# Two attention blocks in one fused kernel: when the second batch's values, the last matches and a bias addition are computed

## The chip, the cores and the metric

The kernel runs on one core of one Trainium2 chip. The metric is the device time of one execution, in microseconds (us). The engines of the core that matter here are TensorE (PE, matrix products and transposes), VectorE (DVE), ScalarE (ACT), GpSimd (POOL) and the queue of SyncE (SP), which issues most transfers. Each works through its own instructions in order and waits on semaphores that the others raise.

## The reference, cut to what matters

Two layers act on `x` of 2 x 1024 tokens by 256 columns, with a context of 2 x 77 rows. Each layer is a gated cross attention and then a gated mixture of eight experts:

```
x = x + tanh(g_xattn[0]) * attention0(layernorm(x), ctx)      # k, v from ctx @ W_qkv, 16 heads of 16, softmax over 77 rows,
                                                              # then x @ W_proj + b_proj
x = x + tanh(g_ffn[0])   * experts0(layernorm(x))
x = x + tanh(g_xattn[1]) * attention1(layernorm(x), ctx)      # idx = argmax of q . ctx per token; the keys and values are those
                                                              # of the context rows so chosen, so that a row counts as often as chosen
x = x + tanh(g_ffn[1])   * experts1(layernorm(x))
```

In attention 1 only the number of times that each context row was chosen enters. The kernel therefore finds each token's best row (a match), adds up how often each row was chosen (a tally), multiplies the values by these counts and masks the rows that were never chosen.

## The kernel before, in words

The tokens lie in 16 tiles of 128, taken in 8 pairs before the attention loop and one by one in it. Tiles 0 to 7 belong to batch 0, tiles 8 to 15 to batch 1. The order on every engine is written out by hand; the semaphores carry the rest.

**Before the loop.** For each pair p, DVE takes mean and variance (`measure`, L937 and L940), POOL makes the reciprocal root (`rstd`, L434 and L435), DVE normalises (`norm`, L949), PE transposes (`turn`, L1603), ACT copies the result out of PSUM (`keep_x_t`, L690), PE multiplies by the query weights (`queries`, L1613) and ACT copies the queries out (`keep_q`, L695). PE runs `turn(p)` ahead of `queries(p - 1)`.

**In attention 0** PE computes the values of batch 0 after `turn(1)` and those of batch 1 after `turn(4)` (`values`, L1589, 40 matmuls each). DVE masks them into their place (`build_values`, L974 to L978): those of batch 0 after `norm(2)`, those of batch 1 after `norm(5)`, ahead of `measure(7)` and `norm(6)`. POOL adds the projection's bias to all of `X` in four instructions of four tiles (L451). Each waits for the norms of its own two pairs; all four stand behind the last `rstd` in POOL's order, so that the first three find their norms done. The addition of the attention's output to tile t (`add_attended`, L1073) waits for the part of the bias addition that holds t.

**In attention 1** PE matches pair p two pairs behind its transposition (`match`, L1630). Two pairs share a PSUM bank: 2, 5, 2 and 7 for the four groups of two pairs. DVE reads a group's best rows (`find_best`, L989 to L995) and adds them into the counts (`add_best`, L1002 and L1004); after the two groups of batch 0, `spread(0)` (L1012) lays the counts out, PE tallies them (`tally(0)`, L1640 and L1642) behind `match(5)`, DVE makes the mask and the values of batch 0 (`count(0)`, L1019 to L1022, and `build_values(0)`). `find_best(2)` stands ahead of `count(0)` in DVE's order, `find_best(3)` behind the first tile's softmax work.

**The loop.** For tile i PE computes the scores (`scores`, L1664, and L1672 in attention 1) into PSUM banks 0 to 3. They hold one tile, so `scores(i)` waits until DVE has read those of tile i - 1. DVE takes maxima and differences (`soften`, L1057 and L1062), ACT the exponentials (L730). In the next pass PE transposes the probabilities (`turn_p`, L1690, in three parts whose results go to banks 4 and 5 in turn), ACT copies them (L723), PE multiplies by the values (`attend`, L1708, into bank 6), DVE divides (`divide`, L1085 and L1087), PE transposes the quotient (`turn_o`, L1724, bank 7) and projects it (`project`, L1731, bank 7). The first scores of attention 0 wait for the values of both batches; the first scores of attention 1 wait for the mask and values of batch 0, for all queries and for the third `find_best`.

The banks of `values` in attention 0 are those of the scores, which is why both batches' values have to be gone before the first scores:

```
            if L and b:
                return 7, 1
            return (2 if f else 0), 1
```

Of the kernel before, what the change touches and what calls it, by code (L numbers as in the profile page):

```python
# [99 lines left out]
def program(nc, x, ctx, g_xattn, g_ffn, wqkv0, wproj0, bproj0, gate0, w1, b1, w2, b2,  # L100
            wq1, wkv1, wc1, gate1, wg1, wu1, wd1, swg, swu, swd, sgw, out):
    with ExitStack() as stack:
# [324 lines left out]
        def pool_layer(pool, L, own):  # L427
# [16 lines left out]
                rstd(p + 1, 2 * (p % 2), 2)  # L444
            if L == 0:
                pool.wait_ge(U["bproj_ready"], 2)
                for g in range(4):

                    pool.wait_ge(a["ln_done"], 2 * g + 2)
                    xg = Xt[:, 4 * g:4 * g + 4]  # L450
                    nc.gpsimd.tensor_tensor(xg, xg, bproj[:, None, :].to_broadcast([P, 4, D]),  # L451
                                            ALU.add).then_inc(a["xb_added"], 1)
# [198 lines left out]
        def v_banks(L, b, f):  # L651


            if L and b:
                return 7, 1
            return (2 if f else 0), 1

        def part_col(L, b, f):
# [6 lines left out]

        def match_bank(n):

            return (2, 5, 2, 7)[n]

        def act_attention(act, L):  # L670
            a, r = A[L], R[L]
# [251 lines left out]
        def dve_attention(dve, L, own, route_first=None):  # L923
# [105 lines left out]
            for p in range(NPAIR):  # L1029
                if p + 1 < NPAIR:  # L1030
                    measure(p + 1)
                norm(p)
                if p == 1:
                    build_keys(0)
                    build_keys(1)
                if L == 0 and p in (2, 5):
                    build_values(p // 4)
                if L and p == 5:
                    find_best(0)
                    add_best(0)  # L1040
            if L:
                find_best(1)
                add_best(1)
                spread(0)
                find_best(2)
                count(0)
                build_values(0)
                add_best(2)

            def soften(i):  # L1050

# [38 lines left out]
            for i in range(NT + 1):  # L1090
                if i < NT:
                    soften(i)
                if L == 0 and i in (HALF_T + 4, HALF_T + 5, HALF_T + 6, NT):
                    route_first(i - HALF_T - 4)
                if 2 <= i <= NT + 1:
                    add_attended(i - 2)
                if L and i == 4:
                    dve.wait_ge(a["o_ready"], i)
                    count(1)
                if 1 <= i <= NT:  # L1100
                    divide(i - 1)
                if L and i == 0:
                    find_best(3)
                if L and i == 1:
                    add_best(3)
                if L and i == 2:
                    spread(1)
                if L and i == 4:
                    build_values(1)
                if L == 0 and i == NT - 1:  # L1110
                    route_first(3)
                if L == 0 and i == NT:
                    route_first(5)
# [450 lines left out]
        def pe_attention(pe, L):  # L1564
# [53 lines left out]
            def match(p):  # L1618

                b, n = p // (NPAIR // 2), p // 2  # L1620
                pe.wait_ge(a["q_copied"], p + 1)
                if p % 2 == 0:
                    if n == 2:
                        pe.wait_ge(a["s77_used"], 1)
                    if n == 1:
                        pe.wait_ge(a["k_built"], 2)
                for q in range(2):
                    at = (2 * (p % 2) + q) * NK
                    for f in range(2):
                        last = nc.tensor.matmul(PS[:, match_bank(n), at:at + NK],  # L1630
                                                QF[1][p][:, f, q * P:(q + 1) * P], CT[:, f, b * NK:(b + 1) * NK],
                                                start=f == 0, stop=f == 1)
                last.then_inc(a["s77"], 1)
# [11 lines left out]
            def scores(i):  # L1645

                b = i // NTB
                pe.wait_ge(a["k_built"], b + 1)
                if L:
                    pe.wait_ge(a["cnt_bias"], b + 1)  # L1650
                if i == 0:
                    if L == 0:
                        pe.wait_ge(U["late_loaded"], 32)
                    pe.wait_ge(a["v_built"], 1 if L else 4)
                    pe.wait_ge(a["q_copied"], NPAIR)
                    if L:
                        pe.wait_ge(a["s77_used"], 3)
                pe.wait_ge(a["q_copied"], i // 2 + 1)
                for f in range(2):
                    for t in range(4):  # L1660
                        if f == t == 0:
                            reach(pe, a["s_used"], 2 * i)
                        r32 = slice(32 * t, 32 * t + 32)
                        last = nc.tensor.matmul(PS[:, t, f * 2 * NK:(f + 1) * 2 * NK],  # L1664
                                                QF[L][i // 2][r32, f, i % 2 * P:(i % 2 + 1) * P],
                                                K[r32, b, 0 if L else f, 2 * t * NK:2 * (t + 1) * NK],
                                                start=True, stop=not L)
                        if f and not L:
                            last.then_inc(a["s_ready"], 1)
                    for t in range(4 if L else 0):  # L1670

                        last = nc.tensor.matmul(PS[:, t, f * 2 * NK:(f + 1) * 2 * NK], onesb[32 * t:32 * t + 1],  # L1672
                                                used[32 * t:32 * t + 1, b, 0:2].rearrange("p h m -> p (h m)"),
                                                start=False, stop=True)
                        if f:
                            last.then_inc(a["s_ready"], 1)

            def turn_p(i, n):

                pe.wait_ge(a["exp_done"], 2 * i + (1 if n == 0 else 2))  # L1680
                reach(pe, a["p_copied"], 3 * i + n - 1)
                if n == 0:

                    reach(pe, U["lg_set"], L * NBATCH + min((i + 1) // 4 - 1, NBATCH - 1))
                    if L == 0 and i == HALF_T + 6:
                        pe.wait_ge(r["sums_read"], 1)
# [100 lines left out]
            for p in range(NPAIR + 2):  # L1787
                if p < NPAIR:
                    turn(p)
                if L == 0 and p == 1:  # L1790
                    values(0)
                if 1 <= p <= NPAIR:
                    queries(p - 1)
                if L and p >= 2:
                    match(p - 2)
                if L == 0 and p == 4:
                    values(1)
                if L and p == 7:
                    tally(0)

            for i in range(NT + 1):
                if i < NT:
                    scores(i)
                if 1 <= i <= NT:
                    turn_p(i - 1, 0)
                    turn_p(i - 1, 1)
# [272 lines left out]
```

## Time and profile before

| | before |
|---|---|
| median of 3 runs | 837.27 us (835.0 to 844.13) |
| the profiled execution, its own time | 840.49 us |
| its span, first to last instruction | 838.5 us |
| mean granted TensorE clock in it | 0.974 of full |
| busy share PE / DVE / ACT / POOL | 95% / 43% / 40% / 47% |

The busy shares are means over the whole span, in which the two expert stages take the most time. The lines that the change touches run in two short stretches: about the first 75 us of the span and about 455 to 525 us. A table of the profile by slices of time, which also lists the TensorE clock granted, shows PE busy for 5 to 9 tenths of the first three slices of 21 us, and one slice of the second attention's start at 8 tenths. An idle time printed in brackets behind a row is that of its engine just before the row, with what ended it.

### The profile page before, as it was taken

To read this page: it belongs to the slowest core of one execution; us is meant where nothing else is said; L and a number is where in the kernel's file an instruction comes from. 1 tells how busy PE (TensorE), PEld (TensorE's weight loads), DVE (VectorE), ACT (ScalarE), POOL (GpSimd) and SP (SyncE) were. 2 spreads that over 40 slices of the span, in tenths; PEclk is the share of its full clock that TensorE was granted. 3 is DMA by queue.
4 is the path that set the end of the run, shared out by engine and by line. 5 is a ranking of instruction groups with operands and counts; after the bars stand their busy time and mean duration, and the time that the engine had idled before them with its cause. 6 is when DMAs were issued, how large, how long until landed. Compare 5 with 4: busy or idle time off the path is not lost.

```text
span 838.5 us, 16185 instructions
## 1 busy us (share of the span) xinstructions
PE 794.1 (95%) x5509; PEld 684.5 (82%) x5510; DVE 362.6 (43%) x937; ACT 333.2 (40%) x885; POOL 394.7 (47%) x482
## 2 busy tenths in 40 slices
PE   5789998799999999999998889999999999999997
PEld 5679997689999999999997878999677777777774
DVE  5547878555111111111111878877484222222227
ACT  2336665343333333333333335656442333333331
POOL 5411112566777777777752301111104666666610
PEclk9969999699999999999999989999999999999999
DMA  7900114555877777777753940100101222212228
GB/s 228 339 2 21 45 52 143 167 144 158 220 208 207 207 205 207 203 192 194 190 140 82 382 129 13 44 28 27 39 20 33 64 62 65 63 60 65 74 86 265
DMA packets 60133, 106.35 MB, mean 127 GB/s; under 512 B 9292, under 2 KB 49823, under 8 KB 55079
## 3 DMA queue, kind: packets, MB, share of 16 engines
q0 software_dynamic: 21312, 66.55, 29.5%
q1 hardware_dynamic: 38039, 38.79, 14.3%
q8 instruction: 39, 0.64, 0.3%
q10 hardware_dynamic: 720, 0.17, 0.1%
q14 instruction: 23, 0.19, 0.1%
HBM read 86.82 MB, written 18.67 MB: 126 GB/s over the span
## 4 chain that ended last, share of the span: by engine, by line
PE 85%; DVE 7%; DMA 4%; issue 2%; ACT 1%; POOL 0%; SPq 0%; DVEq 0%; POOLq 0%; ACTq 0%
PE PS L1877 17%; PE PS L1886 16%; PE PS L1961 14%; PE PS L1980 7%; PE PS L1708 7%; PE PS L1690 5%; PE PS L1731 4%; PE PS L1664 3%; PE PS L1613 3%; DMA arena<-parts 2%; PE PS L1971 2%; PE PS L1952 1%; DMA X<-in_x_dram 1%; PE PS L1589 1%; PE PS L1866 1%
## 5 line engine op out<-in xcount | busy, mean ns | idle before, releaser
L821 ACT ACTIVATE arena<-PS,arena 128x128 f32<-128x128 f32 x312 | 88.9, 368 | 177.2 <-PE PS L1877 177.1
L1877 PEld LDWEIGHTS PS<-arena,W 128*128 128x128 f32 x1248 | 147.5, 194 | 4.5 <-ACT arena L809 2.5
L1877 PE MATMUL PS<-arena,W 128*128 128x128 f32 x1248 | 148.3, 278 | 1.9 <-ACT arena L809 1.8
L1961 PE MATMUL PS<-W 128*128 (+1 forms) x440 | 148.6, 460 | 0.9 <-ACT W L849 0.9
L1886 PE MATMUL PS<-W,arena 128*128 x624 | 141.2, 379 | 0.7 <-DVE arena L1455 0.7
L1886 PEld LDWEIGHTS PS<-W,arena 128*128 128x128 f32 x624 | 115.9, 191 | 15.2 <-issue 1.1
L434 POOL TENSOR_SCALAR small<-small 128x1 f32<-128x1 f32 (+1 forms) x48 | 10.5, 219 | 219.5 <-DVE small L1078 182.3
L1455 DVE TENSOR_TENSOR arena<-PS,AW 128x256 f32<-128x256 f32 x39 | 16.6, 425 | 210.3 <-PE PS L1886 198.7
L1961 PEld LDWEIGHTS PS<-W 128*128 128x128 f32 x440 | 78.7, 190 | 28.2 <-ACT W L849 1.4
L457 POOL DMA_INDIRECT share<-shares,row_of x78 | 73.8, 946 | 25.6 <-issue 23.3
L1708 PEld LDWEIGHTS PS<-W,arena 128*128 128x128 f32 (+1 forms) x640 | 82.4, 198 | 1.6
L1980 PE MATMUL PS<-W 128*128 (+1 forms) x330 | 80.7, 380 | 0.7 <-ACT W L858 0.6
L1708 PE MATMUL PS<-W,arena 128*128 128x51 f32 (+3 forms) x640 | 80.2, 275 | 0.0
L483 POOL DMA_INDIRECT sums<-arena,row_of x39 | 64.1, 1645 | 31.6 <-DVE arena L1457 25.7
L723 ACT ACTIVATE arena<-PS 128x512 f32<-128x512 f32 (+1 forms) x96 | 47.3, 525 | 68.0 <-PE PS L1690 65.7
L1487 DVE TENSOR_TENSOR W<-PS,W 128x352 f32<-128x352 f32 x55 | 28.8, 524 | 101.5 <-PE PS L1961 98.2
L867 ACT ACTIVATE W<-PS 128x352 f32<-128x352 f32 x55 | 25.5, 463 | 109.9 <-PE PS L1961 109.8
L1980 PEld LDWEIGHTS PS<-W 128*128 128x128 f32 x330 | 58.6, 191 | 7.1 <-ACT W L858 1.2
L503 POOL DMA_INDIRECT W<-rows,row_of x39 | 37.9, 971 | 45.9 <-DVE row_of L1147 34.3
L510 POOL DMA_INDIRECT parts<-W,row_of x39 | 39.0, 999 | 37.2 <-DVE W L1505 32.6
L1057 DVE TENSOR_REDUCE small<-PS 128x8 f32<-128x616 f32 x64 | 48.1, 793 | 10.8 <-PE PS L1664 9.6
L1690 PE MATMUL PS<-ident,arena 128*128 128x128 f32 (+1 forms) x320 | 50.8, 293 | 1.2 <-ACT arena L764 0.8
(297 smaller groups left out, 1126.8 us busy)
## 6 DMA issues: line engine op xcount, KB each, us to landing
W<-in_L_ffn_w_dram SPq DMA_DIRECT2D x8, 1024.0 KB, 11.8
rows<-XN SPq DMA_DIRECT2D x32, 128.0 KB, 1.7
arena<-parts SPq DMA_DIRECT2D x16, 256.0 KB, 4.1
W<-in_L_ffn_w_gate_dram SPq DMA_DIRECT2D x8, 352.0 KB, 6.5
W<-in_L_ffn_w_up_dram SPq DMA_DIRECT2D x8, 352.0 KB, 6.7
X<-in_x_dram SPq DMA_DIRECT2D x4, 512.0 KB, 9.8
sums<-X SPq DMA_DIRECT2D x4, 512.0 KB, 3.0
X<-sums SPq DMA_DIRECT2D x4, 512.0 KB, 6.3
```

The costliest lines, as they stand in the source:

```text
L457: pool.indirect_dma_start(share[:, i:i + 1], None, shares[1 if L else 0 if i < FIRST else 2], bass.IndirectOffsetOnAxis(ap=row_of[:, 2, i: ...
L483: pool.indirect_dma_start(sums, bass.IndirectOffsetOnAxis(ap=row_of[:, 1, i:i + 1], axis=0), FB["Y"][:, i % 2], None, compute_op=ALU.add). ...
L510: pool.indirect_dma_start(parts, bass.IndirectOffsetOnAxis(ap=row_of[:, 1, j:j + 1], axis=0), FS["Y"][:, j % 4], None).then_inc(e[f"y_stor ...
L723: nc.scalar.activation(to, PS[0:w, 4 + (3 * i + n) % 2, 0:c * P].rearrange("p (c q) -> p c q", c=c), ACT.Copy).then_inc(a["p_copied"], 1)
L821: last = nc.scalar.activation(FB["HT"][:, u, 4 * s + c], PS[:, 2 * u + s, c * P:(c + 1) * P], ACT.Gelu, bias=BC[:, u, 4 * s + c:4 * s + c ...
L1057: last = own.mark(nc.vector.tensor_reduce(MX[:, 8 * n:8 * n + 8].rearrange("p (t g) -> p t g", t=2), PS[:, 2 * n:2 * n + 2, 0:4 * NK].rear ...
L1690: last = nc.tensor.transpose(PS[0:w, 4 + (3 * i + n) % 2, c * P:(c + 1) * P], s[:, f * HK + j * P:f * HK + j * P + w], ident[:])
L1708: last = nc.tensor.matmul(PS[:, 6, (f * HH + h0) * VW:(f * HH + h1) * VW], PT[0:ROWS[j], f, j], V[0:ROWS[j], b, 0 if L else f, j, h0:h1].r ...
L1877: last = nc.tensor.matmul(PS[:, 2 * u + s, c * P:(c + 1) * P], W1S[q][:, k, (4 * s + c) * P:(4 * s + c + 1) * P], FB["XT"][:, u, k], start ...
L1886: last = nc.tensor.matmul(PS[:, 6, 0:D], FB["HT"][:, u, c], W0b[:, bass.ds(ex * W0E + c * D, D)], start=c == 0, stop=c == FC0 - 1)
L1961: last = nc.tensor.matmul(PS[:, 2 * u + s, 0:F1], FS["XT"][:, u, k], W1a[:, bass.ds(ex * WG1 + (s * KC + k) * F1, F1)], start=k == 0, stop ...
L1980: last = nc.tensor.matmul(PS[:, 6, 0:D], FS["HT"][0:w, i % 2, c], W1b[0:w, bass.ds(ex * WD1 + c * D, D)], start=c == 0, stop=c == 2)
```

## The change

- **Attention 0, values of batch 1.** PE computes them behind `scores(0)` instead of after `turn(4)`, into banks 7, 6 and 5. DVE places them behind `soften(0)` instead of after `norm(5)`. `scores(0)` waits for the values of batch 0 alone; `turn_p(0, 1)`, the first user of bank 5 in the loop, waits for those of batch 1.
- **Attention 0, bias.** All four POOL additions wait for all eight norms.
- **Attention 1, matches.** The third group of matches goes to bank 5 instead of bank 2 and waits for the second `find_best` instead of the first. `tally(0)` stands ahead of `match(5)`, and `scores(0)` ahead of `match(6)` and `match(7)`. `scores(0)` waits for seven copied query pairs and one `find_best`, instead of eight and three. On DVE, `find_best(2)` goes behind `soften(0)`, `add_best(2)` and `find_best(3)` behind `soften(1)` and `divide(0)`, `add_best(3)` one pass later, `spread(1)` one pass later. `turn_p(0, 1)` waits for the third `find_best`. `turn_o(0)` waits for the fourth, as before.

```diff
             if L == 0:
                 pool.wait_ge(U["bproj_ready"], 2)
+                pool.wait_ge(a["ln_done"], NPAIR)
                 for g in range(4):
-                    pool.wait_ge(a["ln_done"], 2 * g + 2)
...
             if L and b:
                 return 7, 1
+            if b:
+                return (6 if f else 7), 5
             return (2 if f else 0), 1
...
-            return (2, 5, 2, 7)[n]
+            return (2, 5, 5, 7)[n]
...
-                if L == 0 and p in (2, 5):
-                    build_values(p // 4)
+                if L == 0 and p == 2:
+                    build_values(0)
...
                 spread(0)
-                find_best(2)
                 count(0)
                 build_values(0)
-                add_best(2)
...
                 if 1 <= i <= NT:
                     divide(i - 1)
+                if L == 0 and i == 0:
+                    build_values(1)
                 if L and i == 0:
+                    find_best(2)
+                if L and i == 1:
+                    add_best(2)
                     find_best(3)
-                if L and i == 1:
+                if L and i == 2:
                     add_best(3)
-                if L and i == 2:
+                if L and i == 3:
                     spread(1)
...
                     if n == 2:
-                        pe.wait_ge(a["s77_used"], 1)
+                        pe.wait_ge(a["s77_used"], 2)
...
-                    pe.wait_ge(a["v_built"], 1 if L else 4)
-                    pe.wait_ge(a["q_copied"], NPAIR)
+                    pe.wait_ge(a["v_built"], nh)
+                    pe.wait_ge(a["q_copied"], NPAIR - 1 if L else NPAIR)
                     if L:
-                        pe.wait_ge(a["s77_used"], 3)
+                        pe.wait_ge(a["s77_used"], 1)
...
+                if L and i == 0 and n == 1:
+                    pe.wait_ge(a["s77_used"], 3)
+                if L == 0 and i == 0 and n == 1:
+                    pe.wait_ge(a["v_built"], 4)
...
+                if L and p == 7:
+                    tally(0)
+                if L and p == NPAIR:
+                    scores(0)
                 if L and p >= 2:
                     match(p - 2)
-                if L == 0 and p == 4:
-                    values(1)
-                if L and p == 7:
-                    tally(0)
             for i in range(NT + 1):
-                if i < NT:
+                if i < NT and not (L and i == 0):
                     scores(i)
+                if L == 0 and i == 0:
+                    values(1)
```

## Rows read from the trace of the kernel before

**Rows 1.** Busy time by stretch, attention 0: length; busy by engine; granted clock; DMA share, GB/s
```profile
26.67:46.75 20.08, 14.73 (x85) 12.57 (x85) 8.18 (x14) 5.00 (x9) 10.24 (x6) 0.92 0.80 256
46.75:58.75 12.00, 8.77 (x62) 7.87 (x62) 6.02 (x8) 4.18 (x7) 0.00 (x0) 0.64 0.01 1
58.75:66.36 7.61, 7.61 (x53) 7.14 (x52) 4.48 (x8) 3.06 (x6) 0.00 (x0) 0.67 0.00 0
66.36:71.90 5.54, 5.42 (x53) 4.90 (x53) 4.58 (x10) 3.44 (x7) 1.07 (x3) 1.00 0.09 27
```

**Rows 2.** Chain of waits, 20 to 52 us: start, length, engine, output, line
```profile
24.67 0.44 PE PS L1603 x4
25.11 1.73 PE PS L1613 x8
26.84 4.46 PE PS L1589 x40
...
35.47 4.79 DVE XN L949 x2
...
45.91 0.61 ACT W L695
...
46.75 0.86 PE PS L1664 x16
```

**Rows 3.** Timeline of DVE, attention 0: start, length, line, operation, idle before
```profile
24.85 0.71 DVE L949 TENSOR_SCALAR XN<-X,small 128x256 f32<-128x256 f32 x2
31.32 0.69 DVE L974 TENSOR_TENSOR W<-PS,maskv 128x512 f32<-128x512 f32 x1 [5.76 <-PE PS L1589]
...
33.10 0.74 DVE L937 BATCH_NORM_STATS2 small<-X 128x6 f32<-128x256 f32 x2
...
49.13 1.50 DVE L1062 TENSOR_TENSOR arena<-PS,small 128x616 f32<-128x616 f32 x2
```

**Rows 4.** Timeline of POOL, the bias additions
```profile
35.41 9.35 POOL L451 TENSOR_TENSOR X<-X,W 128x1024 f32<-128x1024 f32 x4
```

**Rows 5.** Timeline of PE, attention 0, the second tile's scores
```profile
50.78 1.41 PE L1664 MATMUL PS<-W 32*128 32x154 f32 x16 [3.22 <-DVE arena L1062]
```

**Rows 6.** Timeline of PE, attention 1: last matches, tally, first scores, first quotient
```profile
482.54 1.01 PE L1630 MATMUL PS<-CT,W 128*128 128x77 f32 x8
...
487.48 0.42 PE L1642 MATMUL PS<-SQ,XN 128*128 128x77 f32 x2
...
489.51 1.01 PE L1630 MATMUL PS<-CT,XN 128*128 128x77 f32 x8
...
491.54 0.54 PE L1664 MATMUL PS<-W 32*128 32x154 f32 x8
...
495.82 0.90 PE L1664 MATMUL PS<-W 32*128 32x154 f32 x8 [3.29 <-DVE arena L1062]
...
504.36 0.38 PE L1724 MATMUL PS<-ident,arena 128*128 128x128 f32 x2
```

**Rows 7.** Timeline of DVE, attention 1: matches read, counts, first two softmax steps
```profile
482.65 0.23 DVE L992 FIND_INDEX8 W<-W,PS 128x8 uint32<-128x77 f32 x1
...
483.13 1.31 DVE L1004 SCALAR_TENSOR_TENSOR SQ<-iota,W,SQ 128x77 f32<-128x77 f32 x4
...
489.09 0.16 DVE L1019 COPY small<-PS 128x5 f32<-128x5 f32 x1
...
491.25 0.25 DVE L1002 TENSOR_SCALAR SQ<-iota,W 128x77 f32<-128x77 f32 x1
...
495.59 0.67 DVE L989 MAX8 W<-PS 128x8 f32<-128x77 f32 x4
...
497.67 1.50 DVE L1057 TENSOR_REDUCE small<-PS 128x8 f32<-128x616 f32 x2
```

**Rows 8.** Busy time by stretch, attention 1, columns as in the first group
```profile
491.54:495.82 4.28, 0.99 (x25) 0.76 (x25) 4.05 (x9) 0.89 (x3) 0.00 (x0) 0.77 0.10 32
495.82:502.51 6.69, 6.69 (x54) 5.92 (x54) 4.57 (x17) 3.36 (x6) 0.00 (x0) 0.64 0.01 2
```

More of the change, by code:

```diff
@@ L1793, in pe_attention @@
                     queries(p - 1)
+                if L and p == 7:
+                    tally(0)
+                if L and p == NPAIR:
+                    scores(0)
                 if L and p >= 2:
                     match(p - 2)
-                if L == 0 and p == 4:
+            for i in range(NT + 1):
+                if i < NT and not (L and i == 0):
+                    scores(i)
+                if L == 0 and i == 0:
                     values(1)
-                if L and p == 7:
-                    tally(0)
-            for i in range(NT + 1):
-                if i < NT:
-                    scores(i)
                 if 1 <= i <= NT:
```

## The prediction

> **What bounds the kernel now.** I read the table of busy time by stretch first, then the chain of waits through the first attention's start, then the timelines of DVE, POOL and PE there, and the same for the second attention. In the first attention's start, 26.67 to 46.75, PE is busy 14.73 of 20.08 us; to 58.75 it is busy 8.77 of 12.00 us, at 0.64 of the clock; a whole pass costs 7.61 us at 0.67 and 5.54 us at full clock [rows 1]. So PE, the bound of the loop, both idles and runs slowly there. The chain shows why: 40 matmuls of `values(1)` (4.46 us) stand between the query pairs, later comes a `norm` of 4.79 us [rows 2]. That norm's two instructions took 0.71 us at 24.85 [rows 3]; the slow ones run beside POOL's bias additions, four of 2.34 us from 35.41 on [rows 4]. DVE had also waited 5.76 us for `values(1)` before it could go on to the last two norms [rows 3]. Then PE waits 3.22 us between the first two tiles' scores [rows 5] for DVE's softmax work of 3.0 us (47.61 to 50.63) [rows 2, 3]. In the second attention PE is busy without a break until the first scores; then it waits 3.29 us [rows 6], and the clock is low for part of the 6.69 us after that [rows 8].
>
> **First attention, up to the first scores.** Nothing changes until `queries(3)` ends at 26.84 [rows 2]. DVE loses `build_values(1)`: `measure(7)` stood at 33.10 and can start at 24.85 + 0.71 = 25.56 [rows 3]. From `measure(7)` to the last norm it took 35.47 - 33.10 = 2.37 us [rows 2, 3], so that norm starts at 27.9 and, with POOL's additions held back behind it, takes 0.7: 28.6. PE is slower than that: a turn and a queries cost 0.44 + 1.73 = 2.17 [rows 2]. Three of these (pairs 5, 6, 7) and the last 1.73 lead from 26.84 to 35.1, without a wait. From the end of the queries to the scores it is 46.75 - 45.91 = 0.84 [rows 2], so `scores(0)` starts at 35.9: **10.8 us earlier**.
>
> **First attention, the moved work.** `scores(0)` takes 0.86, `values(1)` its 4.46 [rows 2] and ends at 41.3. DVE's `soften(0)` lies under it (36.8 to 39.8), so `scores(1)` follows `values(1)` at once. DVE's `build_values(1)` costs 33.10 - 31.32 = 1.8 [rows 3] and ends at 43.1; `turn_p(0, 1)` waits for it, behind scores and a first part of transposes of about 1.3 together, so some 0.5 us of PE's time are lost there, with the rest of tile 0 queued behind. DVE's `soften(1)` stands behind `build_values(1)`: 43.1 + 3.0 = 46.1, and `scores(2)` cannot start before that, so I take 46.2. It was 58.75: **12.5 us**. Without that cover, `values(1)` would cost its 4.46 again, less the 3.22 us of wait it fills.
>
> **First attention, the clock.** The pass from 58.75 took 7.61 us because of the low clock and the next one 5.54 [rows 1]. PE's waits are now 0.8 and 0.5 us instead of the ones above, so I take full clock: 2.1 us more, **14.6 in all**.
>
> **First attention, POOL.** The four additions start at 28.6 and end at 38.0. The first is wanted by `add_attended(0)` at about 51, so their lateness costs nothing. The last runs beside `soften(0)`. No row shows such a softmax instruction beside a long POOL one. Below, it costs nothing; a gain is excluded, since the addition takes nothing from DVE's list. Above, it is held as the norm was, until the addition ends: 38.0 - 36.8 = 1.2 us. Even then `soften(0)` ends at 41.0, under `values(1)`. I take nothing. POOL's next duty (L434) comes with the first `add_attended`, so no work is late behind the new wait.
>
> **Second attention.** `match(4)` now waits for the second `find_best`, whose last instruction ends at 482.88 [rows 7]; PE was there at 482.54 [rows 6], so the turn, the queries and the tally behind it come 0.4 us late. `tally(0)` overtakes a match, and `match(6)` and `match(7)`, 491.54 - 489.51 = 2.0 us [rows 6], go behind `scores(0)`. It starts at 491.54 - 2.0 + 0.4 = 489.9, if its mask and values are ready: the tally ended at 487.90 [rows 6] and ends at 487.45 now, 0.4 late and a match of 0.85 early; DVE takes 491.25 - 489.09 = 2.2 [rows 7] behind it: 489.7, just in time. `scores(1)` follows 4.28 us behind `scores(0)` because of `soften(0)` [rows 8]: 494.2 instead of 495.82. So **1.6 us** are won to there. The two matches now fill half of PE's wait, whose rest is 1.6 us.
>
> Then DVE gives some back. A `find_best` costs 497.67 - 495.59 = 2.1, an `add_best` 1.3 [rows 7]. The third `find_best` takes the place of the fourth, so `soften(1)` starts 1.6 earlier, at 496.0, and ends at 499.1. Behind it come `divide(0)` (0.7, by the two instructions of like size in [rows 3]), `add_best(2)` and the fourth `find_best`: 503.2. `turn_o(0)` waits for that, with the rest of tile 1 queued behind it on PE; it was at 504.36 [rows 6]. The gain is **1.2 us** with a full clock. With the clock as low as before, tile 0 ends 6.69 us [rows 8] behind `scores(1)`, at 500.9, and `turn_o(0)` comes at 500.9 + 0.7 + 1.3 + 2.1 = 505.0: a loss of 0.6. Both ends go into the range; I take 1.2, since PE's wait is halved.
>
> **Sum.** 14.6 + 1.2 = 15.8 us. What follows either attention waits for its end and not for an hour of the clock: the large loads that still run in the first attention's start (256 GB/s in the mean to 46.75 [rows 1]) are wanted only by the experts. The profiled execution took 840.49 us (span 838.5): 824.7 by its own time. It lies 3.2 above the median of 837.27, so for the median I say **821.5**.
>
> **Rivals.** (1) *The clock still falls in the first attention.* For it: the start keeps short waits, and scores use only 32 rows of the array at a time. Against: PE is busy from 26.84 to 35.1 and through `values(1)`. Price: from `scores(1)` to `scores(2)` it was 58.75 - 50.78 = 8.0 [rows 1, 5] at low clock against 46.2 - 41.3 = 4.9 forecast, and the next pass loses the 2.1; 5.2 in all, and with it the 1.8 of the second attention: 828.5. Chance 0.10. The Trainium skill, "TensorE: Matmul & The Clock Gate", section "A second HAM failure mode: psum-queue depth-cycling", tells of a kernel whose brief idles between groups of matmuls, as it cycles through banks, made the clock swing between its levels; by that rule the time would be this rival's. Here the low stretches stand beside single waits of 3 us [rows 1, 5, 6, 8], which bears the rule out only in part.
>
> (2) *Only the second attention disappoints:* `turn_o(0)` at 505.0, as worked out. 837.27 - 14.6 + 0.6 = 823.3. Chance 0.12.
>
> (3) *The change does not free the norm:* it was slow from the transfers of that time and not from POOL. Then it takes 4.8 us from 27.9 to 32.7, `turn(7)` moves from 31.2 to 32.7, and 1.5 are lost: 823.0. Against: the norm at 24.85 was quick under the same transfers. Chance 0.02.
>
> (4) *Slower:* the clock stays low through the first attention's loop. In the 7.61 us pass at mean 0.67, 5.0 us were at half clock and 2.6 at full; the 5.0 did the work of 5.54 - 2.6 = 2.9, so a whole pass at half clock costs 5.54 x 5.0 / 2.9 = 9.6, 4.0 more. From four such passes on, the 15.8 are gone; slower by 1% (8.4 us) takes six: about 846. The longest such stretch here is about 14 us (0.36 x 12.00 / 0.5 = 8.6, and 5.0) [rows 1], so I give 0.02.
>
> **How the numbers follow.** The forecast has 0.74. A difference of about 1%, 8.4 us, is what a measurement of this kernel can tell from no change, so 828.9 is the border. Forecast and rivals (2) and (3) lie clear of it; rival (1) lies on it, and half of it, with scatter in all the others, gives 0.08 for no change; rival (4) gives 0.02. The range goes down to 817, since a quicker execution than the profiled one lies 2.3 below the median and the sum may miss a further 2, and up to 829, which holds rival (1).
>
> **What would show it.** `scores(0)` of attention 0 at 35.9, `scores(1)` at 41.3, `scores(2)` at 46.2, and the granted clock 1.00 through them; norms of 0.4 us each beside no POOL work; no idle over 1 us on PE there. In the second attention, `scores(0)` 1.6 us nearer to the load of `X` than before and a new wait of `turn_o(0)` on `find_best`. A clock of 0.5 behind 36 us, or softmax instructions of over 2 us beside POOL's, would prove me wrong.

## The result and the profile after

The changed kernel takes 830.06 us in the median of 11 runs (827.55 to 834.24), the kernel before 837.38 us (835.0 to 844.13, 11 runs). The ratio is 0.9892, with a 95% interval of 0.9868 to 0.9915 (the quotient of the two medians, 0.9913, lies inside it). It is faster, by about half of what was forecast (821.5). Its median lies 1.1 us above the upper end of the range; by the ratio it stands at 828.2 of the forecast's 837.27 us, just inside. The profiled execution took 830.06 us, its span is 828.1 us and the mean granted clock 0.983. The page by engine shows PE busy 95% of the span, DVE 43%, ACT 40%, POOL 48%, so the shares hardly moved.

**First attention.** Busy time by stretch, in the columns of [rows 1]: start and end, length, busy time of PE, PE's weight loads, DVE, ACT and POOL, granted clock, share and rate of the transfers. The stretches run from the last unchanged step to `scores(0)`, to `scores(2)`, and over two passes:

```profile
26.67:36.03 9.36, 8.48 (x45) 7.17 (x44) 1.35 (x4) 4.71 (x9) 8.18 (x6) 1.00 1.10 347
36.03:46.59 10.56, 9.83 (x103) 9.09 (x103) 7.79 (x14) 3.81 (x7) 2.02 (x1) 1.00 0.57 179
46.59:52.12 5.53, 5.41 (x53) 4.89 (x53) 4.48 (x8) 3.66 (x7) 0.00 (x0) 1.00 0.00 0
52.12:57.66 5.54, 5.41 (x53) 4.90 (x53) 4.58 (x10) 3.44 (x7) 1.07 (x3) 1.00 0.09 27
```

Against [rows 1], PE is busy nearly throughout and the clock is full in every stretch. The first pass after `scores(2)` costs 5.53 us as the second does; before it cost 7.61. The chain of waits (start, length, engine, output, line) shows what became of [rows 2]:

```profile
31.26 0.44 PE PS L1608 x4
31.69 3.47 PE PS L1618 x16
...
35.19 0.61 ACT W L697
...
36.03 0.81 PE PS L1669 x16
36.84 4.66 PE PS L1594 x40
```

`turn(7)` and the last queries (L1618) follow each other on PE; neither a `norm` nor `values` stands between. The values of batch 1 (L1594) come behind the first scores. The timeline of DVE (start, length, line, operation, idle before and its releaser) answers [rows 3]:

```profile
27.89 0.74 DVE L951 TENSOR_SCALAR XN<-X,small 128x256 f32<-128x256 f32 x2 [0.61 <-POOL small L435]
36.87 1.51 DVE L1057 TENSOR_REDUCE small<-PS 128x8 f32<-128x616 f32 x2 [8.25 <-PE PS L1669]
38.41 1.50 DVE L1062 TENSOR_TENSOR arena<-PS,small 128x616 f32<-128x616 f32 x2
41.52 0.69 DVE L976 TENSOR_TENSOR W<-PS,maskv 128x512 f32<-128x512 f32 x1 [1.60 <-PE PS L1594]
```

POOL's timeline, answering [rows 4]:

```profile
28.77 9.28 POOL L451 TENSOR_TENSOR X<-X,W 128x1024 f32<-128x1024 f32 x4 [0.92 <-DVE XN L951]
```

The last norm took 0.74 us for its two instructions, and the additions start behind it. They end at 38.05, beside the maxima of `soften(0)` (36.87 to 38.38), which took the same 1.51 us as everywhere else.

**Second attention.** Timeline of PE, first scores to the fourth tile's, answering [rows 6]:

```profile
475.87 0.54 PE L1669 MATMUL PS<-W 32*128 32x154 f32 x8
...
480.10 0.54 PE L1669 MATMUL PS<-W 32*128 32x154 f32 x8 [1.30 <-DVE arena L1062]
...
485.07 0.54 PE L1669 MATMUL PS<-W 32*128 32x154 f32 x8
...
488.95 0.44 PE L1733 MATMUL PS<-ident,arena 128*128 128x128 f32 x2 [1.87 <-DVE W L994]
...
495.03 0.89 PE L1669 MATMUL PS<-W 32*128 32x154 f32 x8
```

DVE there, answering [rows 7]. The fourth `find_best` begins with the second row; the third is its last search, which ends at 488.90 and releases PE:

```profile
481.88 1.50 DVE L1057 TENSOR_REDUCE small<-PS 128x8 f32<-128x616 f32 x2
...
487.12 0.68 DVE L991 MAX8 W<-PS 128x8 f32<-128x77 f32 x4 [0.17 <-DVE SQ L1006]
...
488.66 0.24 DVE L994 FIND_INDEX8 W<-W,PS 128x8 uint32<-128x77 f32 x1
```

And by stretch, `scores(1)` to `scores(2)`, then from `turn_o(0)` on, answering [rows 8]:

```profile
480.10:485.07 4.97, 4.77 (x55) 4.08 (x55) 4.58 (x18) 2.89 (x6) 0.00 (x0) 1.00 0.00 0
...
488.95:495.03 6.08, 6.08 (x28) 5.65 (x29) 4.25 (x8) 2.08 (x4) 0.23 (x2) 0.58 0.00 0
495.03:502.84 7.81, 7.81 (x61) 7.20 (x60) 5.58 (x12) 3.55 (x7) 0.82 (x2) 0.67 0.06 18
```

The 3.29 us wait ahead of `scores(1)` has become 1.30, and the clock is full behind it. But `turn_o(0)` now waits 1.87 us for the fourth `find_best`, because it writes into bank 7, where that group's matches lie. Within 1 us behind that wait the granted clock falls to half and stays there for 10.2 us: 2 x ((1 - 0.58) x 6.08 + (1 - 0.67) x 7.81) = 10.3 from these rows, 10.2 from a table by single microseconds.

**Where the time went.** I use three marks in the second attention: t0, its first statistics on the reloaded `X`; `turn_o(0)`; and `scores(7)`. In the profiled executions of before and after, t0 came at 460.26 and 445.95: the first attention, and what follows it unchanged, won 14.3 us. From t0 to `scores(7)` it took 72.93 and 76.12 us: the second attention lost 3.2. Of the 11.1 us left at `scores(7)` 10.4 remain at the end of the span; the last 0.7 I did not follow.

### The profile page after: what moved, and what is told of

Read it like the earlier page. It is cut to its first block, busy times and chain, and to the rows that moved or that the text cites. A ratio compares the mean times of both kernels' runs of the same rounds, so it can differ in the third digit from the quotient of the medians.

```text
span 828.1 us, 16185 instructions
## 1 busy us (share of the span) xinstructions
PE 790.0 (95%) x5509; PEld 680.4 (82%) x5510; DVE 358.7 (43%) x937; ACT 333.2 (40%) x885; POOL 394.3 (48%) x482
## 3 DMA queue, kind: packets, MB, share of 16 engines
q1 hardware_dynamic: 38039, 38.79, 14.3%
## 4 chain that ended last, share of the span: by engine, by line
PE 84%; DVE 7%; DMA 5%; issue 2%; ACT 1%; POOL 0%; SPq 0%; DVEq 0%; POOLq 0%; ACTq 0%
PE PS L1888 17%; PE PS L1897 16%; PE PS L1972 14%; PE PS L1991 7%; PE PS L1717 7%; PE PS L1699 4%; PE PS L1740 4%; PE PS L1618 3%; PE PS L1669 2%; DMA arena<-parts 2%; PE PS L1982 2%; PE PS L1963 1%; DMA X<-in_x_dram 1%; PE PS L1594 1%; PE PS L1877 1%
## 5 line engine op out<-in xcount | busy, mean ns | idle before, releaser
L1492 DVE TENSOR_TENSOR W<-PS,W 128x352 f32<-128x352 f32 x55 | 28.8, 524 | 101.1 <-PE PS L1972 97.8
L1699 PE MATMUL PS<-ident,arena 128*128 128x128 f32 (+1 forms) x320 | 48.9, 284 | 2.0 <-ACT arena L766 0.8
```

The lines of the kernel that those rows point to most:

```text
L1699: last = nc.tensor.transpose(PS[0:w, 4 + (3 * i + n) % 2, c * P:(c + 1) * P], s[:, f * HK + j * P:f * HK + j * P + w], ident[:])
```

## The experiments

The first theory, formed on the two traces: the first part of the change is worth what was forecast; in the second part the wait of `turn_o(0)` pulls the clock down, and that costs more than the part wins. Rivals: DVE's new order costs the time whatever the clock does; the second part is worth something and the first one less than the trace shows.

Each ratio is to the kernel before as run beside the experiment, with medians of 840.54 us (e1 to e4), 840.25 (e5 to e8) and 836.69 (e9 to e12). Totals of different groups therefore compare by their ratios alone. The intervals of e1, e3, e4, e6, e7 and e10 to e12 all overlap with that of the whole change, so what tells these kernels apart is the traces, one execution each.

The marks of all profiled executions, from the timelines of DVE (t0) and PE, with the time that the clock was at half from 18 to 74 us behind t0 (from tables by single microseconds). "Order" is that of the second attention.

| kernel | order | t0 | t0 to `turn_o(0)` | `turn_o(0)` to `scores(7)` | t0 to `scores(7)` | half clock |
|---|---|---|---|---|---|---|
| before | old | 460.26 | 44.10 | 28.83 | 72.93 | 6.8 |
| e1, e10, first part alone | old | 446.40, 448.10 | 44.18, 44.15 | 28.83, 28.83 | 73.01, 72.98 | 6.8, 6.8 |
| e5, e6, halves of the first part | old | 452.88, 448.64 | 44.17, 44.17 | 28.83, 28.88 | 73.00, 73.05 | 3.4, 3.4 |
| e11, first part, wait filled | old | 447.66 | 42.37 | 28.82 | 71.19 | 0 |
| after | new | 445.95 | 43.00 | 33.12 | 76.12 | 10.2 |
| e2, second part alone | new | 460.69 | 43.00 | 33.13 | 76.13 | 10.2 |
| e9, whole change again | new | 448.12 | 43.00 | 30.23 | 73.23 | 3.4 |
| e3, whole change, wait filled | new | 448.03 | 43.00 | 28.79 | 71.79 | 0 |
| e4, `turn_o(0)` later | new, moved | 447.65 | 43.00 | 28.78 | 71.78 | 0 |
| e7, `find_best` earlier | new, moved | 448.84 | 41.56 | 29.12 | 70.68 | 0 |
| e8, e12, both | new, moved | 447.89, 448.04 | 42.75, 47.38 | 28.41, 28.43 | 71.16, 75.81 | 0, 10.2 |

**e1, the first part alone.** The whole change, with the second attention put back:

```diff
-            return (2, 5, 5, 7)[n]
+            return (2, 5, 2, 7)[n]
...
                 spread(0)
+                find_best(2)
                 count(0)
                 build_values(0)
+                add_best(2)
...
-                if L and p == 7:
-                    tally(0)
-                if L and p == NPAIR:
-                    scores(0)
                 if L and p >= 2:
                     match(p - 2)
+                if L and p == 7:
+                    tally(0)
```

> Only the first attention's part of the change: values of batch 1 behind the first scores, bias additions behind all norms; the second attention is as before. Theory A (the second attention's new wait of turn_o(0) on find_best lets the clock fall, and that ate what the first attention won): the first attention's 14.2 us stay whole, 837.4 - 14.2 = 823.2 us, so some 6 us faster than the whole change. Theory C (the second attention's part is worth its forecast 1.2 us, and the missing gain was lost elsewhere): slower than the whole change by 1.2, 831.3 us.

827.16 us (826.28 to 828.42), ratio 0.9857 (0.9826 to 0.9888). `scores(0)` to `scores(3)` of the first attention stand at 36.07, 41.45, 46.62 and 52.15, within 0.04 us of the whole change's; t0 comes 13.9 us earlier than before. The second attention takes its old 73.0 us. Without its second part the change is not slower. The first theory expected it 6 us faster than the whole change; the ratios differ by 0.0035, or 2.9 us, and their intervals overlap.

**e2, the second part alone**, the rest of the diff on the kernel before:

```diff
                 if L and i == 0:
-                    find_best(3)
+                    find_best(2)
                 if L and i == 1:
-                    add_best(3)
+                    add_best(2)
+                    find_best(3)
```

> Only the second attention's part of the change. Theory A: slower than the kernel before by about 4 us, near 841 us, with a PE wait of 1.9 us ahead of turn_o(0) and a stretch of granted clock 0.5 right behind it. Theory C: 1.2 us faster than before, 836.2 us.

844.29 us (836.56 to 846.05), ratio 1.0029 (1.0 to 1.0057). At the marks of the table the trace repeats after's second attention to 0.01 us: `turn_o(0)` 43.00 us behind t0, half clock for 10.2 us, 76.13 in all. The second part alone wins nothing. By the second rival it would have won 1.2 us, which the interval excludes.

**e3, the whole change with PE kept at work through the new wait**, by 16 transposes of the identity matrix whose results nobody reads:

```diff
                 if L and i == 0:
+                    pe.wait_ge(a["o_done"], 1)
+                    for _ in range(16):
+                        nc.tensor.transpose(PS[:, 6, 304:304 + P], ident[:], ident[:])
                     pe.wait_ge(a["s77_used"], 4)
```

> The whole change, and 16 transposes of the identity whose results nobody reads put ahead of the wait of turn_o(0) on find_best, so that PE works while it waits; nothing else moves. Theory A (idle PE, then low clock): the granted clock stays 1.00 from the first to the fifth tile's scores of the second attention and the time falls by some 3 to 4 us against the whole change, to 826 to 827 us. Theory B (the loss is DVE's longer list, and the clock's fall costs nothing that DVE would not cost anyway): no change, 830 us; the added work is at most 1.8 us.

826.63 us (825.54 to 830.89), ratio 0.9859 (0.9822 to 0.9895). The timeline of PE around the wait:

```profile
488.99 1.91 PE L1729 MATMUL PS<-ident 128*128 128x128 f32 x16
491.03 0.44 PE L1736 MATMUL PS<-ident,arena 128*128 128x128 f32 x2
```

and the two stretches behind it:

```profile
491.03:494.65 3.62, 3.62 (x28) 3.47 (x29) 3.55 (x6) 1.72 (x4) 0.00 (x0) 1.00 0.00 0
494.65:500.58 5.93, 5.67 (x61) 5.07 (x61) 5.43 (x13) 3.40 (x8) 1.14 (x3) 1.00 0.08 25
```

`turn_o(0)` comes just as late, 43.00 us behind t0, because DVE's order is the same. But the 28 matmuls behind it take 3.62 us, against 6.08 in after, and the next stretch 5.93 against 7.81: 4.3 us less in all. So DVE's order is not what costs here; the clock is. The first rival falls.

**e4, useful work in the wait.** In the pass of tile 2, `turn_o(0)` goes behind the last part of `turn_p(1)` and the first half of `attend(1)`, and `project(0)` behind the second half:

```diff
+                late = L and i == 2
-                if 2 <= i <= NT + 1:
+                if 2 <= i <= NT + 1 and not late:
                     turn_o(i - 2)
...
                     attend(i - 1, 0)
+                if late:
+                    turn_o(0)
```

> The whole change, but in the second attention's third pass turn_o(0) goes behind turn_p(1, 2) and attend(1, 0), and project(0) behind attend(1, 1): useful work of 1.4 us in front of the wait. Theory A: PE's wait shrinks from 1.9 to about 0.5 us, the clock stays 1.00, scores(3) then waits for DVE's soften(2), some 7.1 us behind scores(2) instead of 10; 826 to 827 us. Theory B: 830 us, as the whole change.

826.44 us (824.88 to 829.76), ratio 0.9853 (0.9818 to 0.9888). The clock stays at 1.00 and the stretch takes 71.78 us, the length of e3.

**e7, the wait shortened at its source.** The fourth `find_best` gets an index tile of its own and goes ahead of `add_best(2)`, what follows it one pass later:

```diff
+        IDX3 = take(4)
...
                 if L and i == 1:
-                    add_best(2)
                     find_best(3)
                 if L and i == 2:
-                    add_best(3)
+                    add_best(2)
```

> The whole change, but the fourth find_best writes its indices to a place of its own and goes ahead of add_best(2); add_best(2), add_best(3), spread(1), tally(1), count(1) and build_values(1) each go one pass later. turn_o(0) then waits 0.5 us instead of 1.9. Theory A: the clock stays 1.00 in the second attention, 825 to 826 us, 4 to 5 us faster than the whole change. Theory B (DVE's list is the cost): its first passes hold 1.3 us less, so 1.3 us faster, 829 us, with the clock's fall still there.

826.94 us (825.18 to 831.13), ratio 0.985 (0.9806 to 0.9895). PE's timeline:

```profile
490.40 0.44 PE L1736 MATMUL PS<-ident,arena 128*128 128x128 f32 x2 [0.44 <-DVE W L995]
```

The wait is 0.44 us, the clock stays full, and 70.68 us is the shortest second attention of all.

**e8, both cures.** e7's order on DVE and e4's on PE.

> Both cures of the second attention together: the fourth find_best ahead of add_best(2) with indices of its own, and turn_o(0) behind attend(1, 0). Theory A: no PE wait over 0.5 us behind the second tile's scores, clock 1.00; from the first statistics of the second attention to the sixth tile's scores 58.5 to 59 us (60.8 before, 64.0 in the whole change, 59.6 with either way of filling the wait); 825 us. If DVE's whole list is the bound there, as long as with the filled wait: 59.6 us, 826.4 us.

825.98 us (825.44 to 826.39), ratio 0.9828 (0.9788 to 0.9868), the stretch 71.16 us. It is the lowest total of e5 to e8. Its interval touches that of the whole change and overlaps with that of the first part alone; e12, the same kernel again, does not bear a lead out.

**e5, the first part's bias edit alone**, on the kernel before:

```diff
                 pool.wait_ge(U["bproj_ready"], 2)
+                pool.wait_ge(a["ln_done"], NPAIR)
                 for g in range(4):
-                    pool.wait_ge(a["ln_done"], 2 * g + 2)
```

> The kernel before with one edit: all four bias additions wait for all eight norms. The last norm takes 0.7 us instead of 4.8, so turn(7) follows queries(5) at once and the first scores come 4.7 us earlier, at 42.0 instead of 46.75 (counted from the start of the span). The wait for soften(0) between the first two tiles' scores stays at 3.2 us and the clock falls in it as before: 4.7 us in all, ratio 0.994. If the clock should stay up there, up to 9 us, 0.989. Rival (the slow norm came from the transfers of that time): no change, 1.000, and the norm stays at 4.8.

834.61 us (831.12 to 835.61), ratio 0.9929 (0.99 to 0.9958). In this execution the values of batch 0, ahead of everything that changes, took 6.58 us instead of 4.61, and `build_values(1)` starts 2.26 us later than in [rows 3]. Less that, `scores(0)` stands at 44.35 - 2.26 = 42.1, 4.7 us earlier than before; the last norm took 0.74 us at 37.73. The 3.22 us wait ahead of `scores(1)` is still there, but the clock was low behind it for 3.4 us only:

```profile
48.38:54.23 5.85, 5.85 (x46) 5.35 (x46) 3.01 (x4) 3.36 (x6) 0.00 (x0) 0.71 0.01 3
54.23:59.77 5.54, 5.42 (x53) 4.90 (x52) 4.48 (x8) 3.17 (x6) 0.00 (x0) 1.00 0.00 0
```

The same two stretches took 7.97 and 7.61 us in before, where the clock was low for 13.6 us behind the same wait [rows 1, 5]: 4.2 us more, and none of it from the bias.

**e6, the values moved, the bias added as before:**

```diff
-                pool.wait_ge(a["ln_done"], NPAIR)
                 for g in range(4):
+                    pool.wait_ge(a["ln_done"], 2 * g + 2)
```

> The kernel before with the first attention's values moved behind the first scores, and the bias additions left where they were. The additions then start with the last norm at 27.9 and hold it 4.8 us, so turn(7) comes at 32.7 and the first scores at 37.6, 1.6 later than with both edits; the rest as there: 12.6 us faster than before in the first attention, ratio 0.985. If POOL's additions also hold soften(0), each of its four instructions grows to over 2 us, and scores(1) comes later than 5.4 us behind scores(0). Rival (the bias edit is worth the 4 us that the norm lost, whatever stands behind it): 4 us less than both edits.

831.07 us (828.99 to 831.49), ratio 0.9891 (0.9838 to 0.9945). The timelines of DVE

```profile
28.34 0.71 DVE L951 TENSOR_SCALAR XN<-X,small 128x256 f32<-128x256 f32 x2
29.66 4.79 DVE L951 TENSOR_SCALAR XN<-X,small 128x256 f32<-128x256 f32 x2 [0.61 <-POOL small L435]
```

and of POOL

```profile
29.60 9.37 POOL L451 TENSOR_TENSOR X<-X,W 128x1024 f32<-128x1024 f32 x4
```

show the held norm again, now at 29.66, beside POOL's additions; the norm just ahead of them took 0.71. `scores(0)` comes at 39.50, less 1.77 us of late start (by the norms) 37.7: 1.7 us later than with both edits. So the bias edit is worth 4.7 us alone and 1.7 once the values are moved. Rival (3) of the prediction, that transfers and not POOL held the norm, falls with e5 and e6.

**e9 and e10, the whole change and its first part again**, on one chip, together with e11 and e12.

> The whole change unaltered, beside the three kernels it is compared with, on one chip. Theory A: 4 us slower than the version with both cures, and 2 to 4 us slower than the first attention's part alone; ratio to the kernel before 0.989 again. Rival (the differences seen so far came from different chips and hours): all four within 1 us.

> Only the first attention's part, again, on the same chip as the whole change. Theory A: 3 us faster than the whole change, ratio 0.985 to 0.986. Rival: equal to it.

e9: 829.33 us (826.21 to 834.28), ratio 0.9895 (0.985 to 0.994). e10: 827.57 us (825.78 to 828.18), ratio 0.986 (0.982 to 0.9899). e9 has after's wait of 1.87 us ahead of `turn_o(0)`, at 491.12, but a shorter fall of the clock behind it:

```profile
491.12:496.41 5.29, 5.29 (x29) 4.89 (x29) 4.08 (x8) 2.08 (x4) 0.00 (x0) 0.68 0.00 0
496.41:502.13 5.72, 5.60 (x62) 5.04 (x61) 5.37 (x13) 3.51 (x7) 1.06 (x3) 1.00 0.07 23
```

3.4 us at half clock instead of 10.2, and the stretch takes 73.23 us instead of 76.12. The price of this wait is thus not a constant of the kernel: it was 4.3 us in two executions (after, e2) and 1.4 in one (e9), against e3. In the totals the whole change lies 1.8 us above e10 and 1.4 above e12, where 2 to 4 and 4 us were expected.

**e11, the first part alone with PE kept at work through the old wait** of 3.29 us ahead of `scores(1)`:

```diff
+                            if L and i == 1:
+                                for _ in range(26):
+                                    nc.tensor.transpose(PS[:, 4, 0:P], ident[:], ident[:])
                             reach(pe, a["s_used"], 2 * i)
```

> Only the first attention's part, with 26 transposes of the identity whose results nobody reads on PE while it waits for the first softmax step of the second attention, 3.3 us in the old order. The low clock behind that wait should go. If DVE's list is what bounds the first passes of the old order anyway, nothing is won: from the first statistics to the eighth tile's scores it stays at 73.0 us, and the time equals that of the first attention's part alone. If the low clock costs there what it costs in the whole change: 2 to 4 us faster.

826.77 us (825.48 to 827.26), ratio 0.9855 (0.9817 to 0.9894), against 0.986 for e10: the totals do not tell the two apart. The traces do. By stretch, `scores(0)` to `scores(1)` and on to `scores(2)`, in e10

```profile
479.38:483.66 4.28, 0.99 (x24) 0.76 (x25) 4.05 (x9) 0.89 (x3) 0.00 (x0) 0.78 0.02 6
483.66:490.40 6.74, 6.74 (x54) 5.97 (x54) 4.57 (x17) 3.36 (x6) 0.00 (x0) 0.63 0.01 2
```

and in e11

```profile
478.93:483.12 4.19, 3.98 (x50) 3.55 (x50) 3.96 (x8) 0.80 (x3) 0.00 (x0) 1.00 0.05 19
483.12:488.18 5.06, 4.58 (x54) 4.08 (x55) 4.76 (x18) 2.98 (x6) 0.00 (x0) 1.00 0.01 3
```

the second stretch falls from 6.74 to 5.06 us, and t0 to `scores(7)` from 72.98 to 71.19. So the old order, too, pays for its wait through the clock: 1.8 us. Up to this run I had taken that low clock to be free, because five traces of the old order had the same length, 72.93 to 73.05, with 3.4 or with 6.8 us of it. That was a coincidence: in the two with 3.4 us (e5, e6), `scores(0)` came 0.75 us later behind t0, about what the shorter fall saved. Their tables by single microseconds show why: the clock had fallen there already, for 3.4 us from about 5 us behind t0, ahead of what the table above counts. Before that fall PE had waited for norms only, 0.66 and 1.03 us in e5.

**e12, both cures again:**

> The whole change with both cures of the second attention (the fourth find_best ahead of add_best(2) with indices of its own, turn_o(0) behind attend(1, 0)), again, beside the whole change. Theory A: about 4 to 5 us faster than the whole change, ratio to the kernel before 0.983 to 0.985. Rival: no faster than the first attention's part alone, whose second attention takes 73.0 us from first statistics to the eighth tile's scores against 71.2 here; then 1.8 us less would have to be lost behind it.

827.9 us (825.25 to 830.93), ratio 0.9864 (0.9821 to 0.9907). Its timeline of PE at the second scores

```profile
482.95 0.54 PE L1672 MATMUL PS<-W 32*128 32x154 f32 x8 [1.30 <-DVE arena L1064]
```

is that of e8 (1.31 us of wait, at 482.04); yet here the clock fell behind it, and in e8 it did not. The two stretches from `scores(1)` on:

```profile
482.95:490.25 7.30, 7.29 (x55) 6.62 (x55) 4.58 (x17) 3.50 (x6) 0.00 (x0) 0.59 0.01 2
490.25:497.76 7.51, 7.51 (x62) 6.37 (x61) 5.40 (x19) 3.14 (x6) 0.00 (x0) 0.72 0.00 0
```

The same kernel took 71.16 and 75.81 us from t0 to `scores(7)`. Of these 4.65 us, 0.77 were lost ahead of `scores(0)`, behind the same early fall as in e5 and e6; from `scores(1)` to `scores(7)` it took 37.01 and 40.90 us. Behind the 1.30 us wait the clock fell in one of eight traces that have it (after, e2, e3, e4, e7, e8, e9, e12); behind the 1.87 us wait in all three that have it (after, e2, e9); behind the 3.29 us wait in all five. Where one of the two longer waits was filled with dummy transposes, it did not fall, in one execution each. e4, e7 and e8 look cured, and e12 shows that a remaining wait of 1.30 us can still be followed by a loss of 3.9 us.

Two limits remain. No run has the 1.87 us wait without the 1.30 us one 9 us ahead of it, so whether it would be enough alone is open. And the length of a wait does not decide by itself: all 14 traces have a wait of 1.74 or 1.75 us near the end of the first attention (PE's first instruction behind it is at 125.94 in after), and the clock fell within 3 us behind it only in e11 and e12.

**All runs together.** The record has the mean granted clock of every run of the experiments. Of the 17 runs of the whole change (after, e9) it is 0.973 to 0.990, and their times go from 826.2 to 834.3 us. Of the 12 runs of the first part alone (e1, e10) it is 0.984 or 0.985, and the times go from 825.8 to 828.4. Of the 12 with both cures (e8, e12), nine have 0.986 to 0.989 and 825.3 to 826.4 us, three have 0.979 or 0.980 and 829.7 to 830.9. So the whole change scatters with its clock where its first part does not, and both cures lose again in some runs.

## Why the prediction was right in the first attention and wrong in the second

**First attention: right, to 0.4 us.** Forecast and measured: last norm at 27.9 and 27.89, taking 0.7 and 0.74; `scores(0)` 35.9 and 36.03; `scores(1)` 41.3 and 41.41; wait of `turn_p(0, 1)` 0.5 and 0.73; `scores(2)` 46.2 and 46.59; clock 1.00 throughout. `scores(3)` stands 14.2 us earlier than before (66.36 to 52.12) [rows 1], where 14.6 was forecast. `soften(0)` beside POOL's last addition was bounded at 0 to 1.2 us of hold and taken at 0; it was 0. Rivals (1), (3) and (4) did not happen, and every mark that was to show them is absent.

**Second attention: right up to `turn_o(0)`, wrong behind it.** `turn_o(0)` was forecast at 503.2, which is 42.94 us behind t0; it came 43.00 behind, and 44.10 before: 1.1 us won, where the step says 1.2. The wait ahead of `scores(1)`, forecast at 1.6, was 1.30. What failed is the sentence that takes the gain on from there, "I take 1.2, since PE's wait is halved". The step weighed the clock behind `scores(1)` and bounded it by a loss of 0.6. It named the new wait of `turn_o(0)` and what is queued behind it, but gave that wait no effect on the clock. From `turn_o(0)` to `scores(7)` it took 28.8 us in e3, where the clock held, and 33.1 in after: 4.3 us lost, so that 1.1 won became 3.2 lost. e3 shows it, since it changes nothing else. Rival (2) named the right place, with a different mechanism and 1.8 us of price instead of 4.4.

There is more to it. The forecast compared with an old order whose clock was low, and counted the end of that as the change's gain. With the clock held in both, the old order takes 71.19 us (e11) and the new one 71.79 (e3): the reordering itself costs 0.6, because `turn_o(0)` comes at 42.37 in the first and at 43.00 in the second, behind the fourth `find_best`. In the old order that `find_best` had long been done. With it moved forward (e7) the new order takes 70.68, 0.5 less than e11.

**From the profiled execution to the median.** The second step that failed is "for the median I say 821.5". It takes the whole sum off a median that lies 3.2 us under the profiled execution. The profiled executions differ by 10.4 us, the medians by 7.3. The sum held two terms that belonged to that execution: the low clock of 13.6 us behind the first attention's 3.22 us wait, which is 2.1 us in `scores(1)` to `scores(2)` and 2.1 in the next pass. In e5 the same wait was followed by 3.4 us of it and both terms were gone. The clocks of the single runs bear out that the executions of the kernel before differ: of its 45 runs beside e1 to e12, 22 have a mean granted clock of 0.979 to 0.986 and took 833.5 to 839.2 us, 23 have 0.968 to 0.976 and took 839.0 to 848.6. The profiled execution, at 0.974, is of the second kind; seven of the 11 runs behind the median of 837.38 took the times of the first. That it is the fall behind the 3.22 us wait that the first kind lacks is argued, not shown: both traces with that start unchanged (before, e2) have the long fall.

The miss of 8.6 us is so made up: 0.3 up to t0, 4.4 in the second, 0.7 behind it, and 3.2 from taking the sum to the median. All four are on the same side.

**Rival (1)'s rule, in the other attention.** The rule quoted for it, from the Trainium skill, "TensorE: Matmul & The Clock Gate", section "A second HAM failure mode: psum-queue depth-cycling", says that brief idles of PE between groups of matmuls can make its clock swing between its levels. In the first attention of after, with waits of 0.88 and 0.73 us, the trace does not show this. In the second attention the clock falls behind 1.87 us (after, e2, e9) and once behind 1.30 us (e12), each time for one stretch behind a wait, not in a swing from group to group. I had weighed the clock's fall in the one place only.

## What to carry to other kernels

A wait of the bounding engine has two prices: its own length, and the clock behind it, which can be the larger one where PE is the bound (1.87 us of wait, 1.4 to 4.3 us behind it). When a change removes one wait of PE and adds a shorter one, cost the new one with the clock it may pull down, and fill it, with later work of the same engine or with dummy work. Compare with the old order after its own wait is filled, not as it stands: in the traces dummy work in the old wait was worth 1.8 us, and the reordering with its wait filled 1.2. Read the price from several executions, since one may lack the fall.

## What the runs showed of the hardware that I had not expected

- **The clock's fall varies between executions of one kernel.** The same wait, placed the same, was followed by 3.4 or 10.2 us at half clock (e9, after), by 3.4 or 13.6 (e5, before), by none or 10.2 (e8, e12). A profile of one execution shows one of these.
- **PE can run at about half its pace while 1.00 is recorded.** The first 40 matmuls of the values took 4.61 us in four executions (before, after, e1, e2) and 5.63 to 6.61 in the ten others; PE's timeline in after and in e9:

```profile
14.04 4.61 PE L1594 MATMUL PS<-AW,arena 128*128 128x128 f32 x40
```

```profile
14.53 6.14 PE L1594 MATMUL PS<-AW,arena 128*128 128x128 f32 x40
```

  In e9 PE's table by stretch (length, busy time with matmuls, granted clock, transfers) gives 11 matmuls for two microseconds there, against 20 in after, at a recorded 1.00:

```profile
14.00:16.00 2.00, 2.00 (x11) 1.00 0.07 24
```

  What decides it the runs do not show; it moves all that follows by 1 to 2 us, and may be part of why the totals of e3 to e12 differ less than their second attentions.
- **POOL's long additions hold some DVE instructions and not others.** A normalisation that reads and writes SBUF took 4.79 us for two beside them (e6) and 0.74 without; maxima that read PSUM took 1.51 us beside the last addition and 1.50 elsewhere. The Trainium skill, "GPSIMD Engine Reference", section "1. Specifications", says that POOL shares its SBUF interfaces with DVE, and names contention with DVE instructions that have two SBUF inputs or run in a two-port mode. The maxima have one large input in their row, in PSUM, and the trace agrees in that they were not held; which of the two the normalisation is, no run here shows.
